# Moving the even-power products and one exponent projection between the units of an attention loop on one core

## The diff under test

The tables of the loop are changed. The key is the unit of the body. In `EVENS` the value gives how many heads ahead of the body's first head the product is, and the side (0 for q, 1 for k). In `JOBS` it gives the same and the third of the queries or keys. Three of the four `even` products move: from units 15, 19 and 24 to 14, 20 and 26. `multiply` stays in units 0, 3, ..., 24. The projection `(3, 0, 0)` of unit 26 becomes `(1, 0, 0)` in unit 0 of the body after it, and `(1, 0, 1)` moves from unit 0 to unit 1. So the three pieces of code that did the first such projection ahead of the loop are dropped.

```diff
 JOBS = {17: (2, 0, 0), 18: (2, 0, 1), 20: (2, 0, 2), 21: (2, 1, 0), 23: (2, 1, 1), 24: (2, 1, 2),
-        26: (3, 0, 0), 0: (1, 0, 1), 2: (1, 0, 2), 3: (1, 1, 0), 5: (1, 1, 1), 6: (1, 1, 2)}
+        0: (1, 0, 0), 1: (1, 0, 1), 2: (1, 0, 2), 3: (1, 1, 0), 5: (1, 1, 1), 6: (1, 1, 2)}
 JPH = 2 * NQ
-EVENS = {2: (1, 1), 15: (2, 0), 19: (2, 1), 24: (3, 0)}
+EVENS = {2: (1, 1), 14: (2, 0), 20: (2, 1), 26: (3, 0)}
...
-                    for k in range(2):
-                        exponent_part(1, 0, 0, k)
...
-                    exponent_job(1, 1, 0, 0)
                     exponent_ahead(0, 0)
...
-                    exponent_job(1, 1, 0, 0)
-
                     def step(j):
```

## The computation

```python
diff = q[:, :, :, None, :] - k[:, :, None, :, :]
s = jnp.where(near0, R, jnp.sin(R * safe) / safe)      # safe is diff, or 1 where diff is 0
score = jnp.prod(s, axis=-1)
a4 = score ** 4
attn = a4 / (jnp.sum(a4, axis=-1, keepdims=True) + EPS)
out = jnp.einsum('bhqk,bhkd->bhqd', attn, v)
```

## The kernel as it stood

| what | value |
|---|---|
| median of 3 runs | 7391.69 us (7359.97 to 7406.48) |
| the profiled execution | 7367.41 us, its span 7365.6 us |
| DVE busy | 5814.6 us, 79% of the span |
| PE busy | 5520.3 us, 75% |
| POOL busy | 4663.8 us, 63% |
| ACT busy | 4361.3 us, 59% |
| `even` on POOL (L1025) | 131 operations, mean 2654 ns |
| `multiply` on POOL (L1020) | 297 operations, mean 2644 ns |
| the six DVE products (L997) | 2592 of each of two kinds, means 951 and 949 ns |

### Profiler output for the unedited kernel

How to read it: one execution, slowest core, us unless ns; L and a number is a source line. 1 busy time by engine, 2 the same in 40 slices (tenths; PEclk the granted TensorE clock), 3 DMA queues, 4 the chain that set the end, 5 groups by cost and what they waited for, 6 DMA issues and landing times. The chain is left out here.

```text
span 7365.6 us, 98942 instructions
## 1 busy us (share of the span) xinstructions
PE 5520.3 (75%) x25873; PEld 2329.4 (32%) x25873; DVE 5814.6 (79%) x6424; ACT 4361.3 (59%) x5647; POOL 4663.8 (63%) x2209
## 2 busy tenths in 40 slices
PE   1101018888888888888888988888889888885787
PEld 1101003333333333333333333333333333332555
DVE  4234119999999899989998999999999989995444
ACT  3233117677667677767776777776777667773111
POOL 1121128777777787778887888777888778873000
PEclk6555559999999999999999999999999999997666
DMA  5776845555555555555555555555555555553010
GB/s 145 175 188 162 220 154 158 163 162 163 164 162 163 165 166 162 166 159 165 167 173 160 176 169 166 167 166 163 170 168 167 162 168 170 169 163 117 20 30 23
DMA packets 303806, 1140.45 MB, mean 155 GB/s; under 512 B 36941, under 2 KB 67892, under 8 KB 288756
## 3 DMA queue, kind: packets, MB, share of 16 engines
q1 hardware_dynamic: 303220, 1133.75, 52.3%
HBM read 797.41 MB, written 343.39 MB: 155 GB/s over the span
## 5 line engine op out<-in xcount | busy, mean ns | idle before, releaser
L756 PE MATMUL f_slots<-f_wq,f_wk 108*128 108x384 f16 x13828 | 3094.1, 335 | 441.1 <-DVE f_prod L997 211.0
L997 DVE SCALAR_TENSOR_TENSOR f_expo<-f_slots,f_expo 128x768 f32<-128x768 f32 x2592 | 2464.9, 951 | 381.4 <-POOL f_expo L1031 211.4
L997 DVE SCALAR_TENSOR_TENSOR f_prod<-f_slots,f_prod 128x768 f32<-128x768 f32 x2592 | 2460.0, 949 | 46.1 <-PE f_slots L756 43.1
L1037 POOL TENSOR_TENSOR f_prod<-f_prod,f_expo 128x768 f32<-128x768 f32 x864 | 1808.7, 2093 | 679.9 <-DVE f_prod L997 672.1
L756 PEld LDWEIGHTS f_slots<-f_wq,f_wk 108*128 108x128 f16 x13828 | 1059.8, 99 | 2644.4 <-DVE f_prod L997 974.1
L1031 POOL TENSOR_TENSOR f_expo<-f_expo,f_last 128x768 f32<-128x768 f32 x865 | 1624.1, 1878 | 357.3 <-ACT f_last L890 351.1
L883 ACT ACTIVATE f_prod<-f_slots 128x768 f32<-128x768 f32 x865 | 699.2, 808 | 680.0 <-PE f_slots L756 680.0
L890 ACT ACTIVATE f_last<-f_slots 128x768 f32<-128x768 f32 x865 | 701.9, 811 | 660.0 <-PE f_slots L756 657.7
L747 PE MATMUL f_slots<-f_ex 98*128 98x384 f16 x5190 | 1021.5, 334 | 76.8 <-ACT f_prod L883 56.4
L897 ACT ACTIVATE f_pow<-f_prod,f_r 128x768 f32<-128x768 f32 x864 | 803.2, 930 | 215.7 <-POOL f_prod L1037 215.7
L773 PE MATMUL f_av_ps<-f_pow,f_vv 128*17 128x384 f32 x3456 | 735.1, 504 | 217.1 <-ACT f_pow L901 215.3
(11 more groups left out here) (131 smaller groups left out, 3146.5 us busy)
## 6 DMA issues: line engine op xcount, KB each, us to landing
f_wq<-s_feat SPq DMA_DIRECT2D x195, 648.0 KB
f_wk<-s_feat SPq DMA_DIRECT2D x195, 648.0 KB
s_feat<-f_part SPq DMA_DIRECT2D x396, 288.0 KB, 9.0
f_uu<-s_qtrig SPq DMA_DIRECT2D x301, 216.0 KB
f_vb<-s_qtrig SPq DMA_DIRECT2D x301, 216.0 KB
f_uu<-s_ktrig SPq DMA_DIRECT2D x297, 216.0 KB
f_vb<-s_ktrig SPq DMA_DIRECT2D x297, 216.0 KB
f_odd<-s_qpows SPq DMA_DIRECT2D x66, 576.0 KB
```

The lines of the kernel that those rows point to most:

```text
L756: mm = nc.tensor.matmul(slots[:, slot, k, 0:QC], wk[:, par, pair, kt], wq[:, par, pair, q], start=True, stop=True)
L997: nc.vector.scalar_tensor_tensor(limb, slots[:, CHAIN_SLOTS[c % 2], :, 0:QC], GNORM, limb, ALU.mult, ALU.mult).then_inc(chained, 1)
L1037: nc.gpsimd.tensor_tensor(prod[:, w % RING], prod[:, w % RING], expo[:, w % RING], ALU.mult).then_inc(completed, 1)
```

## On the chip

Run time stayed within half a per cent, down by 0.38%.

The kernel after took 7356.81 us and the kernel before 7394.40 us (medians of 20 runs each). The ratio is 0.9962, with a 95% interval of 0.9946 to 0.9978: 0.4% faster, where 7040 us was forecast. The execution that was profiled had a span of 7351.0 us.

What follows compares the result with a forecast made beforehand. DVE was taken to set the loop's pace, except where POOL's join came too late. Removing collisions was to save 11.0 us a body, 352 us over 32 bodies, from 7394.40 us to 7040 us, range 6950 to 7190.

Steps and rivals of the forecast that it cites:

- the collisions and their removal: Loop, units 15 to 20 and 24 to 26: POOL's even products beside multiplies cost 4.0 and 9.0 us too many.
- 11.0 us a body: Whole loop: gain left after load-wait and new-place costs, 352 us over 32 bodies.
- two units, some 12 us, later, past the longest wait of 9.3 us: POOL, even product moved from unit 24 to 26: starts some 12 us later, so its load no longer holds it.
- 13.0 us a body: Units 15 to 20 and 24 to 26: excess time, 4.0 and 9.0 us, including 4.37 us of load wait.
- The other side: Units 0 and 21: PE stands before projections, or load lands later, costing like old places; about 7420 us; within 1%: 0.06.

## Looking back

### Why the prediction was wrong

**The main cause.** The one DMA queue that SP fills was at its limit in the kernel before and after. A body (two heads, 27 units of the loop) moves 28.9 MB (839.55 MB in 5100 us, at 175.59 us a body). Three kernels that move this much, the two here and one with a load moved earlier in SP's order, took 175.6 to 177.1 us a body, and in each of them a packet was under way for 99.9% of the time or more. With 3.5 or 2.65 MB a body less to move (so that part of the scores came from stale data) and all else as in the kernel after, the kernel took 7037.42 and 7030.85 us, where the kernel after takes 7356.81: about 320 us stood in the queue.

**What was right: the collisions and their removal.** The prediction said that POOL's even products and its multiplies collide, and that even products put in the unit before a multiply would take 11.0 us a body out of the loop. In units 3 to 26 a body became 10.96 us shorter, and DVE's waits for POOL's join, 200.4 us, left the list. A part of that, though, was the wait for the load, which only went over to units 0 to 2: with the queue relieved in both kernels, units 3 to 26 became 8.1 us shorter (from 152.74 to 144.69).

**The step that failed: the product that waits for its load moves "two units, some 12 us, later, past the longest wait of 9.3 us".** This is the even product that went from unit 24 to unit 26. The step took the time at which its load lands as fixed, and put the product behind it. But the load stands in a queue that is hardly ever empty, and here the queue fell behind as soon as the engines ran faster. After three bodies of 167 us SP issued this load 44.3 us after the start of unit 18 (median), where it had been 30.3. In bodies in which POOL waited the product began 62.1 us after that start, where it had been 51.7. So the wait was not passed but rose from 109.2 to 278.9 us, with PE, at the projection of unit 0, and POOL both held up. Units 0 to 2 gave back 11.11 us, all of the 10.96 won elsewhere.

The 12 us were too many as well. POOL came to this product 44.8 us after the start of unit 18 before and 52.0 after (medians), only 7.2 us later: units 18 to 23 had become about 1.8 us shorter, and no multiply of 2.64 us stands ahead of it in its new unit. That alone would have cost little, as before, in bodies 5 to 31, the product began 54.0 us after that start at the latest. What cost the time is that the load came some 10 us later.

**A term that was mis-sized.** The prediction counted 13.0 us a body as too many in the units with collisions, the load's wait among them, and kept 11.0 of it as what the move would bring. With the feature load of every second head cut to an eighth in both kernels, which relieves the queue, a body fell from 171.69 to 165.63 us, so the change is worth 6.1 us there and not 11.0 (7224.81 and 7037.42 us in all). A part of the 11 was the queue's in the first place: the relief alone took 3.9 us off a body of the kernel before. Another part is new work in units 0 to 2, for which the prediction's sum has no term: with the queue relieved they took 20.94 us after and 18.95 before. Of this 1.83 us is in unit 1, which had no projection before; that the projection is the cause was not tried.

**The other side, as named.** The prediction named a load that lands later still, with PE in order before the projection, as the way to no gain, with 6% for a result within 1%. That is what happened, though the prediction gave no cause for a later landing. What could have told how likely it was stands in the trace of the kernel before: a packet was under way in all but 0.1% of the time, and from 1500 to 6600 us SP spent over 4 us in each of 96 issues, where half of all took less than 0.8.

**Why the DMA share did not warn.** The profile shows the DMA engines 55% busy in the kernel before (from 1500 to 6600 us), which looks like slack. It is the mean of 16 engines, and the last section shows what it hides. The page Perfetto Trace Analysis of the Trainium skill, section Identifying the Most-Contended Engine, says that occupancy misleads for DMA because there are 16 engines. The trace agrees: the share was 55%, and yet a packet was under way in all but 0.1% of the time.

### What to carry to other kernels

Before pricing a stall that ends at a DMA, ask whether the queue ahead of that DMA ever runs empty. Here it did not, and moving the consumer back moved the wait along with it.

The issuing engine shows it, but its list of waits is not enough. Before the change SP still waited 930.8 us for DVE, and only after it 46.9, though the queue was at its limit in both. The long issues tell more: from 1500 to 6200 us there were 87 of over 4 us before and 178 after, and with the feature load of every second head cut to an eighth there were 17 and 35.

And take the first few bodies apart from the steady ones. This loop started at 167 us a body while SP fell some 24 us behind, and then settled at about 175.

### What the runs showed of the hardware

A queue at its limit here shows the DMA engines little more than half busy. During the stretch in which SP stood 11.85 us in one issue, the DMA shares of the kernel after were (stretch, its length, POOL's busy time, PE's clock, DMA share of 16 engines, GB/s):

```profile
3308.00:3312.00 4.00, 4.00 (x3) 1.00 0.69 162
3312.00:3316.00 4.00, 3.21 (x2) 1.00 0.48 171
3316.00:3320.00 4.00, 2.66 (x2) 1.00 0.37 140
3320.00:3324.00 4.00, 2.69 (x2) 1.00 0.28 111
```

The packets' records say how. While the feature load of a head moved, which is made of loads of 36 rows, 12 packets were under way for most of the time (86% of 3294 to 3298 us). From 3314 to 3318 us it was 6 for 77% of the time, and from 3322 to 3326 us 4 for 82%: read as engines, that is 12, 6 and 4 of 16, or shares of 0.75, 0.375 and 0.25. Over the whole loop 8.8 packets were under way on average. The page DMA: Bandwidth & Descriptors of the Trainium skill, section Why a DMA increments its semaphore by 16 and not by 1, says that a DMA is spread over the largest number of engines, up to 16, that divides the size of the slowest dimension on both sides. 12 for 36 rows agrees with that, as do 6 and 4 for loads of six and four groups of rows.

The MB alone did not price the queue either. In the kernel after, packets were under way for the whole 175.7 us of a body. With 3.5 MB a body less of the 36-row loads it was an estimated 159.3 us (96.2% of 165.63), and with 2.65 MB less of the loads by groups 159.0 (96.1% of 165.48): about as much for three quarters of the MB. No run here changed how a load is split or put loads on a second queue, so what either would bring is open.
